# Loads of the first layer regrouped: attention weights right behind the first tile of x, constants and embedding in two parts, the first tile normed alone

## The chip, the cores and the metric

The kernel runs on the eight cores of one Trainium2 chip, one sequence of the batch on each core, with no exchange between cores. The metric is the device time in microseconds (us) of the slowest core. A single execution was profiled for the traces; the times are of other executions.

## The reference

Each core takes x of 1024 tokens by 128 features in float32. The outer function is two residual blocks:

```python
x = x + _layernorm(_L0_attn_ref(_layernorm(x), ...))
x = x + _layernorm(_L0_ffn_ref(_layernorm(x), ...))
```

`_L0_attn_ref` is the part that the change touches. It scales its input by the square root of 128, adds a sinusoidal position embedding and runs four encoder layers. Each layer is: a layer norm with scale and bias, the products q, k and v with biases, linear attention with 16 heads of 8 features (`elu(q)+1` and `elu(k)+1`; the sum over tokens of k times v; a division by q times the sum of k), the product with Wo, a residual; then a second layer norm, a product to 512 features, relu, a product back to 128, a residual. A last layer norm with scale and bias follows. `_L0_ffn_ref` is a gated network with ternary weights: silu times a linear part, two hidden layers of 512 with gelu, and a product down to 128.

## The kernel before, in words

**Tiling.** Activations lie with features on the 128 partitions and tokens along the free axis: `xc` is 128x1024. Work goes by four segments of 256 tokens (s = 0 to 3); two segments are a tile (t = 0, 1) of 512 tokens, which is what one load of x brings. Float32 products are made exact by splitting both sides into a high part in the engine's reduced float32 type and the rest: `whi`/`wlo` for weights, `hhi`/`hlo` for activations. A part called hi is a copy on ScalarE, a part called lo is a subtraction on GpSimd or VectorE. Five engines run programs written out by hand at the end of the function; each is a fixed order, and semaphores alone tie them together. So the place of a call in these lists sets what queues behind it.

**Loads.** SyncE issues all loads of its queue in order (lines 1038 to 1065): both tiles of x (256 KB each, L1055), the embedding `emb` (512 KB, L1056), the bias row of layer 0 (L1052, behind the memset of `br`), then per layer the weights in two pieces: Wq, Wk, Wv and W1 (448 KB, L1046, semaphore `wa_in`) and W2 with Wo (320 KB, L1047, `wb_in`), and at the end of the first batch `fw` (2.8 MB, L1062). ScalarE issues the small vectors `vec` (L1115) and the constants `cst` (L1116, 256 KB: identity, mask of heads, `rowdiff`, centring matrix), each in one piece.

**The start of the kernel, x to the state.** For each segment VectorE takes mean and variance of the tokens (`dve_stats0` L224, `dve_aggregate0` L231), ScalarE the reciprocal root (`act_rs0` L409, L411), VectorE writes the normed tokens (`dve_norm0` L239, into `qp`), TensorE transposes them (`pe_transpose0` L553) and VectorE adds the embedding (`dve_embed` L247), which gives `xc` and raises `x_ready[s]`. In the order before, the statistics of segment 2 stand ahead of the norms of segments 0 and 1, those of segment 3 behind them, and `dve_embed(0)` and `(1)` follow behind those.

**Folding the norm into the weights.** Scale and bias of a layer norm are folded into the weights: `folds` (L275, L276) builds two 128x128 matrices, `pe_fold` (L576) multiplies them with the loaded weights (n = 0: Wq, Wk, Wv, 384 columns; n = 1: W1, 512 columns), `dve_plus` (L282) adds one to part of the bias row, `dve_fold_add` (L290) writes product plus bias back to `wall`. Then `act_qkv_hi` (L416) and `dve_qkv_lo` (L524) or `pool_w_lo` (L519) split them. For layer 0 all of it lies in the start; for the later layers in the shadow of the layer ahead. `dve_row_sums` (L297) and `pool_centre` (L511, L514) centre W2 and Wo; `pe_m` (L667) and the split of W2 need that.

**The norm in the layers.** Per segment: square of `xc` on ScalarE (`act_square` L431) or GpSimd (L506), sum over partitions by a product with ones (`pe_var` L588), logarithm and exponential on ScalarE (L450, L455), then on VectorE `dve_hi` (L313) and `dve_full` (L323, or L320 for the last segment), and `lo` (L330).

**TensorE's order.** Eleven warm-up products (L547), the wait for the constants, transposes 0 and 1, `pe_var(0, 0)`, `pe_fold(0, 0)`, `pe_var(0, 1)`, transposes 2 and 3, `pe_constants` (L560, L561), `pe_fold(0, 1)`, and then layer 0: `pe_var(0, 2)`, the key and value products `pe_kv_hi` (L605, L606) and `pe_kv_lo` (L614), `pe_var(0, 3)` between them, the q products (L630 to L637), the sums of k times v (`pe_kvsum` L647) and so on. `pe_fold(0, 1)` waits for `x_ready[3]`, since its bank holds a transpose.

## Time and profile before

| what | value |
|---|---|
| runs of the kernel before | 198.49, 199.26, 199.49 us; median 199.26 us |
| profiled execution: its own time | 197.69 us |
| profiled execution: span of the slowest core, first to last instruction | 195.9 us |
| spans of the eight cores | 193.2 to 195.9 us |
| instructions of the slowest core | 3057 |
| busy, slowest core: TensorE / VectorE / ScalarE / GpSimd | 174.0 / 144.1 / 126.0 / 73.0 us |
| chain that ended last: TensorE / VectorE / ScalarE / DMA | 66 / 16 / 6 / 5% |

The span is what the trace shows of one core; the time of an execution holds some 1.8 us around it (197.69 against 195.9). All positions below are microseconds from the first instruction of the core named. Engines are PE (TensorE's products; PEld its weight loads), DVE (VectorE), ACT (ScalarE), POOL (GpSimd), SP (SyncE); a name with q is the engine's instruction queue issuing a load. "L588" is a line of the kernel; a float32 product or transpose on TensorE is two instructions, so a transpose of two chunks stands as x4.

### The profile page before, as it was taken

What the parts mean: (1) busy time and instruction counts of PE and PEld (TensorE: products, weight loads), DVE (VectorE), ACT (ScalarE), POOL (GpSimd) and SP (SyncE); (2) the same over time, 40 slices, a digit from 0 to 9 for tenths busy, and PEclk for the clock granted to TensorE, in tenths of its full rate; (3) what the DMA queues carried; (4) which work ended last, traced back from release to release, by engine and by line L of the source; (5) the groups of instructions that cost most, each with busy time, mean ns of one, the idle gap of its engine ahead of it and who ended that gap; (6) DMA issues with size and microseconds to landing.
All of it is one profiled execution on the core that took longest, in us unless ns stands there. A gap on an engine that the chain in (4) does not pass through costs nothing.

```text
span 195.9 us, 3057 instructions; the slowest of 8 cores (193.2 to 195.9 us)
## 1 busy us (share of the span) xinstructions
PE 174.0 (89%) x954; PEld 144.5 (74%) x954; DVE 144.1 (74%) x374; ACT 126.0 (64%) x308; POOL 73.0 (37%) x95
## 2 busy tenths in 40 slices
PE   7269989889999789999999999999489989999970
PEld 8148867679887679887989857899367667888850
DVE  0658887897888898988898877979829656555264
ACT  2134857757787757787786867735436179998461
POOL 8032542708755708655737456100217120000020
PEclk9756999999999999999999999999979999999999
DMA  4999405000005000000000000000000000000012
GB/s 112 274 303 338 159 3 162 0 1 3 0 0 162 5 0 0 0 2 3 0 0 0 3 2 0 0 3 2 3 3 3 0 0 2 0 3 0 0 38 69
DMA packets 2618, 8.13 MB, mean 42 GB/s; under 512 B 420, under 2 KB 932, under 8 KB 2472
## 3 DMA queue, kind: packets, MB, share of 16 engines
q1 hardware_dynamic: 2312, 7.62, 12.3%
q10 hardware_dynamic: 288, 0.28, 0.7%
q8 instruction: 10, 0.16, 0.3%
q14 instruction: 8, 0.07, 0.1%
HBM read 7.38 MB, written 0.52 MB: 40 GB/s over the span
## 4 chain that ended last, share of the span: by engine, by line
PE 66%; DVE 16%; ACT 6%; DMA 5%; issue 4%; POOL 1%; DVEq 0%; SPq 0%; ACTq 0%; POOLq 0%
PE bank L866 8%; PE bank L869 8%; PE bank L588 8%; DMA wall<-wpack 5%; PE bank L576 4%; PE bank L622 4%; PE bank L620 4%; PE bank L621 4%; PE bank L673 4%; PE bank L695 3%; PE bank L656 3%; PE bank L696 3%; PE bank L704 3%; PE bank L647 3%; PE bank L614 2%
## 5 line engine op out<-in xcount | busy, mean ns | idle before, releaser
L330 POOL TENSOR_TENSOR hlo<-hf,hhi 127x256 fp32r<-127x256 f32 x28 | 20.6, 742 | 16.2 <-DVE hf L323 15.4
L519 POOL TENSOR_TENSOR wlo<-wall,whi 128x512 fp32r<-128x512 f32 (+1 forms) x11 | 13.3, 1210 | 23.3 <-ACT whi L416 23.3
L492 ACT ACTIVATE ahi<-bank 128x512 fp32r<-128x512 f32 x32 | 16.5, 604 | 7.3 <-PE bank L704 7.3
L588 PE MATMUL bank<-sq,ones 128*128 128x256 f32 x64 | 19.8, 409 | 1.0 <-ACT sq L431 1.0
L450 ACT ACTIVATE bank<-bank 128x256 f32<-128x256 f32 x32 | 11.7, 365 | 13.7 <-PE bank L588 13.4
L695 PE MATMUL bank<-hhi,whi 128*128 128x256 f32 x64 | 17.5, 308 | 3.3 <-DVE wall L290 3.2
L379 DVE SCALAR_TENSOR_TENSOR alo<-bank,ahi 128x512 fp32r<-128x512 f32 x32 | 19.5, 678 | 0.0
L313 DVE TENSOR_TENSOR hhi<-xc,bank 127x256 fp32r<-127x256 f32 x32 | 13.4, 419 | 6.5 <-ACT bank L455 6.1
L866 PE MATMUL bank<-ahi,fhi 128*128 128x512 f32 x40 | 16.0, 400 | 1.5 <-DVE g L905 0.8
L620 PE MATMUL bank<-ahi,whi 128*128 128x256 f32 (+1 forms) x48 | 16.0, 334 | 0.0
L695 PEld LDWEIGHTS bank<-hhi,whi 128*128 128x128 f32 x64 | 12.0, 188 | 5.1 <-DVE wall L290 3.6
L696 PE MATMUL bank<-hhi,wlo 128*128 128x256 f32 x64 | 15.7, 280 | 0.0
L869 PE MATMUL bank<-alo,fhi 128*128 128x512 f32 x40 | 15.6, 391 | 0.0
L431 ACT ACTIVATE sq<-xc 128x256 f32<-128x256 f32 x27 | 11.0, 415 | 7.0 <-DVE xc L385 3.7
L622 PE MATMUL bank<-alo,whi 128*128 128x256 f32 (+1 forms) x48 | 15.3, 319 | 0.0
L621 PE MATMUL bank<-ahi,wlo 128*128 128x256 f32 (+1 forms) x48 | 15.3, 319 | 0.0
L540 POOL TENSOR_TENSOR flo<-fw,fhi 128x512 fp32r<-128x512 f32 x11 | 13.9, 1281 | 0.0
L588 PEld LDWEIGHTS bank<-sq,ones 128*128 128x128 f32 x64 | 10.8, 197 | 4.0 <-ACT sq L431 2.7
L955 ACT ACTIVATE g<-bank,vec 128x512 f32<-128x512 f32 x16 | 11.5, 719 | 3.3 <-PE bank L869 3.3
L866 PE MATMUL bank<-ghi,fhi 128*128 128x512 f32 x32 | 12.6, 395 | 0.0
L869 PE MATMUL bank<-glo,fhi 128*128 128x512 f32 x32 | 12.6, 392 | 0.0
L455 ACT ACTIVATE bank<-bank 128x256 f32<-128x256 f32 x32 | 11.9, 373 | 0.6
(154 smaller groups left out, 492.3 us busy)
## 6 DMA issues: line engine op xcount, KB each, us to landing
fw<-fpack SPq DMA_DIRECT2D x1, 2816.0 KB, 19.1
wall<-wpack SPq DMA_DIRECT2D x4, 448.0 KB, 7.0
wall<-wpack SPq DMA_DIRECT2D x4, 320.0 KB, 7.4
xt<-x SPq DMA_DIRECT2D x2, 256.0 KB, 5.0
emb<-embed SPq DMA_DIRECT2D x1, 512.0 KB, 7.8
out<-ob SPq DMA_DIRECT2D x4, 128.0 KB, 1.9
cst<-consts ACTq DMA_DIRECT2D x1, 256.0 KB, 6.5
br<-brow SPq DMA_DIRECT2D x4, 3.5 KB
```

The lines of the kernel that those rows point to most:

```text
L330: engine.tensor_tensor(feats(hlo)[:, seg(s)], product, feats(hhi)[:, seg(s)], ALU.subtract).then_inc(lo_done[s], 1)
L379: dve.scalar_tensor_tensor(alo[:, m, tile(t)], bank(4 * t + m), 0.0, ahi[:, m, tile(t)], ALU.max, ALU.subtract).then_inc(rlo_done, 1)
L492: act.activation(ahi[:, m, tile(t)], bank(4 * t + m), ACT.Relu).then_inc(rhi_done, 1)
L540: pool.tensor_tensor(flo[:, w], fw[:, w], fhi[:, w], ALU.subtract).then_inc(flo_done, 1)
L588: pe.matmul(rstd(j, s), ones[:, :], sq[:, seg(s)], start=True, stop=True).then_inc(var_done, 1)
L620: pe.matmul(out_ap, lhi, rhi, start=start, stop=False)
L621: pe.matmul(out_ap, llo, rhi, start=False, stop=False)
L622: return pe.matmul(out_ap, lhi, rlo, start=False, stop=stop)
L695: pe.matmul(o, whi[:, l % 2, w1_cols(m)], hhi[:, seg(s)], start=s % SPT == 0, stop=False)
L696: pe.matmul(o, wlo[:, l % 2, w1_cols(m)], hhi[:, seg(s)], start=False, stop=False)
L866: pe.matmul(out_ap, fhi[:, w], xh, start=start, stop=False)
L869: return pe.matmul(out_ap, fhi[:, w], xl, start=False, stop=stop)
```

## The change

SyncE's order becomes: x tile 0, then Wq, Wk, Wv of layer 0 alone (192 KB, semaphore `wq_in`), the embedding of tile 0 (256 KB), the bias row, x tile 1, the embedding of tile 1, W1 of layer 0 (256 KB, `wa_in[0]`), W2 with Wo, both pieces of layer 1, the bias row of layer 1, `fw`. The constants come in two loads of 128 KB: identity and `rowdiff` (`cst_in`), then mask and centring matrix (`late_in`). `br` is cleared in two memsets. The two fold matrices of layer 0 are built by ScalarE, ahead of its first roots, and not by VectorE; the addition to the bias row of layer 0 and the lo part of its Wq, Wk, Wv go from VectorE to GpSimd. VectorE norms tile 0, adds the fold, embeds tile 0, and only then takes the statistics of tile 1. TensorE makes `pe_fold(0, 0)` ahead of the first transposes. `dve_row_sums(0)` goes behind `plus(dve, 1)`, from between segments 2 and 3 of the norm.

```diff
...
-CI, CM, CR, CC = 0, P, 2 * P, 3 * P
+CI, CR, CM, CC = 0, P, 2 * P, 3 * P
+CNOW = 2 * P
...
     emb = emb.reshape(P, CH, D).transpose(2, 1, 0).reshape(D, T)
-    return np.concatenate([eye, mask, rowdiff, centre], axis=1), np.ascontiguousarray(emb)
+    return np.concatenate([eye, rowdiff, mask, centre], axis=1), np.ascontiguousarray(emb)
...
         wa_in, wb_in, br_in = ([sem(f"{n}{l}") for l in range(L)] for n in ("wa_in", "wb_in", "br_in"))
-        cst_in, vec_in, emb_in, fw_in = sems("cst_in vec_in emb_in fw_in")
+        cst_in, late_in, vec_in, wq_in, fw_in = sems("cst_in late_in vec_in wq_in fw_in")
+        emb_in = [sem(f"emb_in{t}") for t in range(TILES)]
...
             dve = nc.vector
-            if s == 0:
-                dve.wait_ge(emb_in, 16)
+            dve.wait_ge(emb_in[s // SPT], 16)
...
             dve = nc.vector
+            dve.wait_ge(late_in, 16)
+            dve.wait_ge(vec_in, 16)
...
-        def dve_plus(l):
-            dve = nc.vector
-            dve.wait_ge(br_in[l], 16)
-            dve.tensor_scalar(br[:, l % 2, 0:2 * D], br[:, l % 2, 0:2 * D], ident[:, P - 1:P], None, ALU.add).then_inc(plus_done, 1)
+        def plus(engine, l):
+            engine.wait_ge(br_in[l], 16)
+            engine.tensor_scalar(br[:, l % 2, 0:2 * D], br[:, l % 2, 0:2 * D], ident[:, P - 1:P], None, ALU.add).then_inc(plus_done, 1)
...
             dve.wait_ge(kvsum_mm, l + 1)
+            if l == 0:
+                dve.wait_ge(late_in, 16)
...
             act.activation(r, r, ACT.Exp, scale=-0.5, bias=0.5 * math.log(D)).then_inc(rs0_done, 1)
+        def act_folds0():
+            act = nc.scalar
+            act.wait_ge(vec_in, 16)
+            act.wait_ge(cst_in, 16)
+            for fold, s, b in ((fold1, VS1, VB1), (fold2, VS2, VB2)):
+                act.activation(fold[:, 0, 0:P - 1], rowdiff[:, 0:P - 1], ACT.Identity, scale=vec[:, s:s + 1])
+                act.activation(fold[:, 0, P - 1:P], vec[:, b:b + 1], ACT.Copy).then_inc(fold_in, 1)
...
-        def dve_qkv_lo(l):
-            dve = nc.vector
-            dve.wait_ge(qkvhi_done, l + 1)
-            dve.tensor_tensor(wlo[:, l % 2, OQ:OW1], wall[:, l % 2, OQ:OW1], whi[:, l % 2, OQ:OW1], ALU.subtract).then_inc(qkvlo_done, 1)
...
             pe.wait_ge(f_const, 1)
+            pe.wait_ge(late_in, 16)
...
             half = (w.stop - w.start) // 2
-            pe.wait_ge(wa_in[l], 16)
+            pe.wait_ge(wq_in if l == 0 and n == 0 else wa_in[l], 16)
...
                         sp.wait_ge(qkvlo_done, l - 1)
-                    sp.dma_start(wall[:, l % 2, 0:OW2], wpack[:, l * WCOLS:l * WCOLS + OW2]).then_inc(wa_in[l], 16)
+                    if l == 0:
+                        sp.dma_start(wall[:, 0, OW1:OW2], wpack[:, OW1:OW2]).then_inc(wa_in[0], 16)
+                    else:
+                        sp.dma_start(wall[:, l % 2, 0:OW2], wpack[:, l * WCOLS:l * WCOLS + OW2]).then_inc(wa_in[l], 16)
...
-                for t in range(TILES):
+                def load_x(t):
                     sp.dma_start(xt[:, t * TC:(t + 1) * TC, :], x[:, t * TC * D:(t + 1) * TC * D].rearrange("p (c d) -> p c d", d=D)).then_inc(x_in[t], 16)
-                sp.dma_start(emb[:, :], embed).then_inc(emb_in, 16)
+                def load_embed(t):
+                    sp.dma_start(emb[:, tile(t)], embed[:, tile(t)]).then_inc(emb_in[t], 16)
+                load_x(0)
+                sp.dma_start(wall[:, 0, 0:OW1], wpack[:, 0:OW1]).then_inc(wq_in, 16)
+                load_embed(0)
...
                 load_bias(0)
+                load_x(1)
+                load_embed(1)
                 load_weights(0)
+                load_weights(1)
+                sp.wait_ge(br_set, 2)
                 load_bias(1)
-                load_weights(1)
...
                 pool.memset(ones[:, :], 1.0).then_inc(ones_set, 1)
-                pool.memset(br[:, :, :], 0.0).then_inc(br_set, 1)
+                pool.memset(br[:, 0, :], 0.0).then_inc(br_set, 1)
...
                 pool.memset(hlo[:, :].bitcast(F32), 0.0).then_inc(set_done, 1)
+                pool.memset(br[:, 1, :], 0.0).then_inc(br_set, 1)
...
                 pool.memset(eps[:, :], EPS_LN)
+                pool.wait_ge(cst_in, 16)
+                plus(pool, 0)
                 pool_final_shift()
-                pool.wait_ge(cst_in, 16)
+                pool_qkv_lo(0)
...
                 act.dma_start(vec[:, :], vecs).then_inc(vec_in, 16)
-                act.dma_start(cst[:, :], consts).then_inc(cst_in, 16)
+                act.dma_start(cst[:, 0:CNOW], consts[:, 0:CNOW]).then_inc(cst_in, 16)
+                act.dma_start(cst[:, CNOW:CCOLS], consts[:, CNOW:CCOLS]).then_inc(late_in, 16)
                 act.preload_act_table_set("natural_log_exp_and_others")
-                for s in range(SEGS):
-                    act_rs0(s)
+                act_folds0()
+                act_rs0(0)
+                act_rs0(1)
+                act_qkv_hi(0)
...
                 act_square(0, 1)
+                act_rs0(2)
+                act_rs0(3)
...
                     act_rstd(2 * l, 0)
-                    if l == 0:
-                        act_qkv_hi(0)
...
                 dve_aggregate0(1)
-                dve_stats0(2)
...
                 dve_norm0(1)
+                dve_fold_add(0, 0)
+                dve_embed(0)
+                dve_embed(1)
+                dve_stats0(2)
...
                 dve_aggregate0(3)
-                dve_embed(0)
-                dve.wait_ge(cst_in, 16)
-                dve.wait_ge(vec_in, 16)
-                folds(dve, 0)
-                dve_plus(0)
-                dve_embed(1)
...
                 dve_norm0(3)
-                dve_fold_add(0, 0)
...
                         dve_hi(0, 0)
+                        dve_full(0, 0)
...
                         dve_embed(3)
-                        dve_qkv_lo(0)
-                        dve_full(0, 0)
...
                     dve_low_max(old[3:])
-                    if l == 0:
-                        dve_row_sums(0)
...
                     if l == 0:
-                        dve_plus(1)
+                        plus(dve, 1)
+                        dve_row_sums(0)
...
                         folds(dve, 2)
-                        dve_plus(2)
+                        plus(dve, 2)
...
                         folds(dve, 3)
-                        dve_plus(3)
+                        plus(dve, 3)
...
                 pe.wait_ge(cst_in, 16)
+                pe_fold(0, 0)
...
                 pe_var(0, 0)
-                pe_fold(0, 0)
...
                 pe_transpose0(3)
```

## Rows read from the trace of the kernel before

**Rows 1.** The view of all cores: span and mean granted TensorE clock.
```profile
core 0: 195.9 us, clock 0.964
...
core 2: 195.2 us, clock 0.990
...
core 4: 195.6 us, clock 0.990
```

**Rows 2.** First L605 product on cores 0, 4, 2 (timeline of PE: start, us, what).
```profile
18.56 0.47 PE L605 MATMUL bank<-whi,hhi 128*128 128x256 f32 x1
...
18.30 0.47 PE L605 MATMUL bank<-whi,hhi 128*128 128x256 f32 x1
...
15.97 0.47 PE L605 MATMUL bank<-whi,hhi 128*128 128x256 f32 x1
```

**Rows 3.** Chain that ended last, core 0, first 18 us (start, us, what).
```profile
2.83 10.03 DMA wall<-wpack
12.91 1.65 PE bank L576 x4
...
15.41 0.85 PE bank L553 x4
...
16.91 1.57 PE bank L576 x4
```

**Rows 4.** Busy time in two stretches, core 0; PEclk is the granted clock.
```profile
7.50:12.90 5.40, 2.33 (x6) 1.08 (x6) 4.69 (x23) 2.16 (x8) 1.64 (x4) 0.52 1.03 267
12.90:17.50 4.60, 4.59 (x16) 4.19 (x17) 2.51 (x7) 1.49 (x4) 0.00 (x0) 0.50 1.05 351
```

**Rows 5.** Timeline of VectorE, core 0 (start, us, what, idle before).
```profile
4.42 0.87 DVE L224 BATCH_NORM_STATS2 st<-xt 128x6 f32<-128x128 f32 x4 [4.42 <-DMA xt<-x]
...
7.42 0.49 DVE L224 BATCH_NORM_STATS2 st<-xt 128x6 f32<-128x128 f32 x2 [1.84 <-DMA xt<-x]
7.83 1.10 DVE L239 TENSOR_SCALAR qp<-xt,mv,rs 128x128 f32<-128x128 f32 x4
...
10.34 0.35 DVE L282 TENSOR_SCALAR br<-br,cst 128x256 f32<-128x256 f32 x1
...
10.94 1.25 DVE L239 TENSOR_SCALAR qp<-xt,mv,rs 128x128 f32<-128x128 f32 x4
14.59 0.56 DVE L290 TENSOR_TENSOR wall<-bank,br 128x384 f32<-128x384 f32 x1 [2.40 <-PE bank L576]
15.06 0.41 DVE L313 TENSOR_TENSOR hhi<-xc,bank 127x256 fp32r<-127x256 f32 x1
15.87 0.85 DVE L247 TENSOR_TENSOR xc<-bank,emb 128x256 f32<-128x256 f32 x2 [0.40 <-PE bank L553]
...
20.61 0.81 DVE L297 TENSOR_REDUCE rsum<-wall 128x5 f32<-128x640 f32 x1
...
24.00 1.40 DVE L282 TENSOR_SCALAR br<-br,cst 128x256 f32<-128x256 f32 x1
```

**Rows 6.** Loads, core 0: KB and us from issue to landing; SyncE's issue of the embedding.
```profile
emb<-embed SPq DMA_DIRECT2D x1, 512.0 KB, 7.8
...
cst<-consts ACTq DMA_DIRECT2D x1, 256.0 KB, 6.5
...
1.63 0.42 SPq L1056 DMA_DIRECT2D emb<-embed  x1
```

**Rows 7.** Timeline of ScalarE, core 0.
```profile
5.48 0.20 ACT L409 ACTIVATE rs<-mv 128x2 f32<-128x2 f32 x1 [2.56 <-DVE mv L231]
...
28.06 0.37 ACT L480 ACTIVATE bank<-bank 128x256 f32<-128x256 f32 x1 [2.19 <-PE bank L656]
```

**Rows 8.** Timeline of GpSimd, core 0.
```profile
4.67 0.62 POOL L254 TENSOR_SCALAR kbc<-ones,vec 128x128 f32<-128x128 f32 x1 [0.31 <-DMA vec<-vecs]
...
21.87 1.26 POOL L514 TENSOR_TENSOR wall<-wall,rsum 128x640 f32<-128x640 f32 x1
23.97 1.28 POOL L519 TENSOR_TENSOR wlo<-wall,whi 128x512 fp32r<-128x512 f32 x1 [0.84 <-ACT whi L416]
```

**Rows 9.** First statistics on VectorE, core 4.
```profile
6.63 0.87 DVE L224 BATCH_NORM_STATS2 st<-xt 128x6 f32<-128x128 f32 x4 [6.63 <-DMA xt<-x]
```

## The prediction, written before the changed kernel had run

> **What bounds the kernel now.** I read the view of all cores first, then the places of one marker on three cores, then the chain of waits of the slowest core up to that marker, and the timelines of the engines beside it.
>
> Cores 0, 2 and 4 span 195.9, 195.2 and 195.6 us [rows 1]. My marker is the first key/value product of layer 0 (L605): from there on TensorE has steady work. It starts at 18.56 on core 0, 18.30 on core 4 and 15.97 on core 2 [rows 2]. Subtracting gives what follows the marker: 177.3, 177.3 and 179.2 us. So the start of the kernel differs by 2.6 us between cores, the rest by some 2 us, and the slowest core is whichever has the largest sum. Two thirds of the span are not touched by this change; the question is how much earlier the marker comes, on which cores, and whether it reaches the end. Behind the marker the work of one core hangs together from layer to layer, so I take a shift there one for one.
>
> On core 0 the chain up to the marker is a wait for the weights, landed at 2.83 + 10.03 = 12.86, and then TensorE without a gap: the fold product 12.91 to 14.56, a variance to 15.41 (0.85), four transpose instructions to 16.26 (0.85), the constants to 16.91 (0.65), the second fold product 1.57 [rows 3], and one variance. TensorE is busy 4.59 of the 4.60 us from 12.9 to 17.5, at granted clock 0.50, its lower level of 1.2 GHz; before that it was busy 2.33 of 5.40 us [rows 4]. So most of the 5.7 us between 12.9 and the marker is work that only waited for the weights, and nearly all of it runs at the lower clock.
>
> **The loads.** SyncE's queue takes its bytes mostly in order. On core 0 tile 0 of x (256 KB) has landed at 4.4 and tile 1 (512 KB in all) at 7.4, since the statistics start then [rows 5]; the embedding (1024 KB) at 1.63 + 7.8 = 9.4 [rows 6]; the weights (1472 KB) at 12.9 [rows 3]. I read the new landings off this line by bytes ahead, estimates all: Wq, Wk, Wv (448 KB) 6.6; first half of the embedding (704) 8.2; the bias row with it; tile 1 of x (960) 9.2, so 1.8 later than now; second half of the embedding (1216) 10.9; W1 (1472) 12.9 as before. The constants land 6.5 us after an issue near 1.2, at 7.7 [rows 6]. Their first half is bounded by 4.4 (with tile 0) and 7.7; I take 6.0, the middle, as the rings share. SyncE issues three loads more at about 0.42 each [rows 6], but no longer waits for the whole memset of the bias row, and bytes, not issues, are behind these landings: nothing. ScalarE issues one more load, ahead of a table load, and is idle for 2.56 us until 5.48 [rows 7]: nothing.
>
> **Tile 0, core 0, new order.** ScalarE builds the fold matrices from 6.0: two short activations of 0.20 [rows 7] and two of 127 columns, between 0.20 and the 0.37 of 256 columns [rows 7]. Pipelined that is 0.6 to 0.8; the first matrix is there at 6.5. The roots follow, so the norm can start at about 7.2 where it starts at 7.83 now [rows 5], and takes 1.10: done 8.3. GpSimd adds to the bias row: 0.62 for 128 columns [rows 8], so some 1.2 for 256, against 0.35 on VectorE [rows 5]; from 6.2 to 7.4, ahead of its use at 8.3: nothing. If the bias row landed 0.9 later it would begin to cost. Its final shift (0.62) and the lo part of the weights, up to 1.0, by the 1.28 for 512 columns [rows 8], lie beside VectorE's statistics; the key products need that part only 5 us later. The fold product starts at 6.6 and takes 0.8 (higher clock) to 1.65 (as now), so it is done by 8.3 either way. Fold addition (0.56) and two embeddings (0.85 [rows 5]), pipelined 1.2, bring VectorE with the charge of 0.15 below to 9.6, and tile 1 of x, landed at 9.2, is hidden.
>
> Here a rule weighs against the edit. VectorE's addition to the bias row takes 0.35 alone and 1.40 when GpSimd's subtraction (23.97 to 25.25) runs beside it [rows 5, 8]; the norm beside GpSimd's fold takes 1.25 and not 1.10 [rows 5]. In the sum I charge the norm of tile 0 with 0.15, from the nearer row. The Trainium skill (GPSIMD Engine Reference, section 1, Specifications) says that GpSimd's SBUF interfaces are shared with VectorE and collide with its two-port modes and two-input instructions. By the skill alone the two GpSimd additions beside the norm would cost more, up to 1 us, and the gain would be that much smaller.
>
> **Tile 1, core 0.** From the first statistics to the first root 5.48 - 4.42 = 1.06 [rows 5, 7], roots 0.45, norm 1.25, hi and full of segment 0 (0.41 each, pipelined 0.7), embeddings 0.85 [rows 5]: 4.3 in all, so `x_ready[3]` at 9.6 + 4.3 = 13.9. W1 is there at 12.9. The variances, transposes and constants (0.85 + 0.85 + 0.85 + 0.65) are done in the gaps before. The marker then needs the second fold product and one variance: 4 x 0.43 + 0.85 = 2.55 at the lower clock, 1.3 at the higher (half). Marker at 16.5 or 15.2 against 18.56: 2.1 or 3.4 us earlier. At the lower clock the products right behind the marker also run at half speed, where now the clock is back at 17.5: eight of them at 0.12 more each, 0.9. I take a gain of 2.2 for core 0, ends 1.2 and 3.4.
>
> **Core 4 and core 2.** On core 4 tile 0 of x lands at 6.63 [rows 9], 2.2 later than on core 0. Its whole new chain hangs on that tile and not on W1. Its first root is possible at 6.63 + 1.06 = 7.7, but stands behind the fold matrices; with the constants' first half at 7.3 (an estimate, with the late tile) those are done at 8.1 and the norm starts at 8.5. VectorE is through tile 0 2.4 later, as on core 0, at 10.9; `x_ready[3]` at 15.2, marker at 16.5 to 17.8 against 18.30. I take 1.3, ends -0.4 (with the 0.9) and 1.8. Core 2 has its marker at 15.97 already; the same chain from earlier landings gives 14.2 to 15.4, I take 1.2.
>
> **Row sums.** The sums leave their place between segments 2 and 3, where `hi` of segment 3 starts at about 21.5 behind a root, right when the sums are done (20.61 + 0.81 [rows 5]): nothing gained there. They now follow the bias addition. But GpSimd then waits for them, so its subtraction no longer collides: 0.35 + 0.81 in place of 1.40, 0.25 gained on every core, on the path, since key parts and their sums queue behind. What is late next is GpSimd's centring: sums ready near 25.1, a small product, 1.26 [rows 8], done 26.7; ScalarE copies W2 (0.64, an estimate from the 0.37 of half that width) by 27.4, and its next work waits until 28.06 [rows 7]. Margin 0.7: nothing.
>
> **The sum.** Core 0: 195.9 - 2.2 - 0.25 = 193.5. Core 4: 195.6 - 1.3 - 0.25 = 194.1. Core 2: 195.2 - 1.2 - 0.25 = 193.8. Slowest 194.1, 1.8 less. The profiled execution took 197.69, so 195.9 on its scale; the median run took 199.26, 1.57 more; a rest as long as core 2's (179.2) on a core that starts as late as core 0 would give that much. I take the difference to the median: 199.26 - 1.8 = 197.5 us.
>
> **Rivals.** (1) *The lower clock eats it.* TensorE's work up to 13.9 is spread thin; now, with 2.33 of 5.40 us busy, the clock stayed at 0.5 and came back only after 4.6 us without a gap [rows 4]. If it comes back 4.6 us after 13.9, at 18.5, core 0 gains 1.2, core 4 nothing, core 2 about 0.3; the slowest core falls by 0.5: 198.7 us. Against: the stretch before 13.9 has about 5 us of work in the 7 us from 6.6, thicker than now. The Trainium skill (TensorE: Matmul & The Clock Gate, What's actually happening) has throttled as the default and activity releasing it; what that makes of the time is this rival. Chance 0.22.
>
> (2) *Tile 1 of x comes too late: slower.* 448 KB more stand ahead of it. The place is the first statistics of segment 2, with all of VectorE's order behind it. At the lower clock the marker stands 4.3 + 2.55 = 6.9 behind the landing, so it decides from 11.7 on. If the tile landed where the weights land now, 12.9, the marker would be at 19.8, 1.2 later, less 0.25: 200.2 us. For it: the last 448 KB took 3.5 us here, the 512 KB before them only 2.0. Against: 960 KB are less than the 1024 that land at 9.4. Chance 0.08.
>
> (3) *No effect at the end.* The early stage is not the limit on the core that is slowest, or a first tile as on core 4 falls with a long rest: within 0.8 us, 198.7 to 199.3. Chance 0.08. That the program does not do what the change says I exclude: each wait has its own semaphore.
>
> My forecast, a gain of 1 to 3.3 us, has 0.62.
>
> **Numbers.** A measurement here tells 0.5%, about 1.0 us, from nothing. Forecast 0.62 counts as faster, with 0.04 of rival 1. Rival 1's rest, rival 3 and a little of rival 2 are within 0.5%: 0.26. Slower 0.08. The range reaches down to a gain of 3.3 (core 0 at the higher clock, and no late first tile) and up to rival 1 and the edge of rival 2: 196.0 to 199.7.
>
> **What would show it.** Right: the first fold product at 6.5 to 8 and the marker at 15 to 17.5 on core 0; statistics of segment 2 starting behind the embeddings with no wait for x; L282 at 24 down to 0.35; the distance from marker to end shorter by 0.25. Wrong: a wait for x or for the bias row longer than 0.5; a granted clock of 0.5 up to 18 or later; ScalarE waiting for centring ahead of L480; or the marker 2 us earlier on core 0 and the time unchanged, which would mean that the rest of some core, not the start, sets the end.

## The result, and the profile after

| what | before | after |
|---|---|---|
| median of 12 runs each, same chip | 198.87 us | 200.16 us |
| ratio after / before, 95% interval | | 1.0071 [1.0048, 1.0094] |
| slowest core's span, profiled execution | 195.9 us (core 0) | 198.7 us (core 7) |

The change makes the kernel 0.7% slower, some 1.3 us. I had forecast 197.5 us with a range up to 199.7 and 0.08 for slower: wrong in sign, and the time is outside the range. One of the twelve executions of the kernel before (214.25 us) was in a slower state of the chip; the ratios, and the spans averaged over executions further down, leave such executions out.

The view of all cores, of the changed kernel:

```profile
core 0: 196.2 us, clock 0.973
core 1: 196.3 us, clock 0.956
core 2: 194.7 us, clock 0.971
core 3: 197.3 us, clock 0.965
core 4: 196.0 us, clock 0.954
core 5: 196.9 us, clock 0.956
core 6: 196.7 us, clock 0.964
core 7: 198.7 us, clock 0.957
```

Against [rows 1], core 0 hardly moved, and another core is now the slowest. Core 0 shows first what I had reasoned about. TensorE and VectorE on core 0, timeline (start, us, what, idle before and what ended it):

```profile
6.46 0.89 PE L585 MATMUL bank<-wall,fold 128*128 128x192 f32 x4 [0.97 <-ACT fold L424]
...
13.82 2.04 PE L585 MATMUL bank<-wall,fold 128*128 128x256 f32 x4
15.66 1.06 PE L597 MATMUL bank<-sq,ones 128*128 128x256 f32 x2
16.16 0.77 PE L614 MATMUL bank<-whi,hhi 128*128 128x256 f32 x1
```

```profile
7.07 1.40 DVE L241 TENSOR_SCALAR qp<-xt,mv,rs 128x128 f32<-128x128 f32 x4 [1.50 <-ACT rs L415]
...
9.63 0.86 DVE L226 BATCH_NORM_STATS2 st<-xt 128x6 f32<-128x128 f32 x4
```

The first fold product starts at 6.46, the norm at 7.07, the statistics of tile 1 at 9.63 without a wait, the second fold product at 13.82 and the marker (the first key/value product, now L614) at 16.16, against 18.56 [rows 2]. On this core the chain that I had worked out up to the marker held within 0.4 us, though weights and tile 1 landed 1.1 and 1.5 sooner than I had them. Yet its span did not fall: from the marker to the end it took 177.3 us before and 180.0 after. On core 7 the working did not hold. The chain that ended last, core 7:

```profile
1.16 7.82 DMA cst<-consts
...
9.07 0.40 ACT fold L423
...
9.85 0.09 ACT fold L424
9.95 0.10 ACT rs L413
10.07 0.21 ACT rs L415
10.31 0.36 DVE qp L241 x2
...
12.83 2.07 PE bank L597 x4
14.91 1.12 PE bank L561 x4
...
16.78 2.04 PE bank L585 x4
18.82 0.85 PE bank L597 x2
19.68 0.21 PE bank L614
```

The first half of the constants lands at 8.98, ScalarE builds the fold matrices, takes the roots, and only then can VectorE norm tile 0, 3.2 us later than on core 0. Its timeline has that idle time by name, and the loads of core 7 (KB, us from issue to landing) show the landings behind it:

```profile
5.99 0.87 DVE L226 BATCH_NORM_STATS2 st<-xt 128x6 f32<-128x128 f32 x4 [5.99 <-DMA xt<-x]
10.31 1.12 DVE L241 TENSOR_SCALAR qp<-xt,mv,rs 128x128 f32<-128x128 f32 x4 [3.17 <-ACT rs L415]
```

```profile
cst<-consts ACTq DMA_DIRECT2D x2, 128.0 KB, 8.1
...
wall<-wpack SPq DMA_DIRECT2D x1, 192.0 KB, 7.6
```

The two halves of the constants take 8.1 us in the median, the first 7.8, where the whole took 6.5 on core 0 before [rows 6] and 5.2 on core 7. All eight cores of the changed kernel show this wait of VectorE for the roots, 1.13 to 3.56 us long, and none shows one for tile 1 of x. And the clock, core 7, by stretch (the last three columns are granted clock, DMA share, GB/s):

```profile
2.00:8.00 6.00, 3.14 (x19) 2.95 (x18) 1.15 (x8) 1.28 (x1) 2.40 (x5) 0.95 0.80 192
8.00:13.00 5.00, 2.64 (x9) 1.98 (x10) 2.69 (x9) 2.52 (x11) 2.06 (x3) 0.50 0.99 290
13.00:18.00 5.00, 4.90 (x15) 3.62 (x16) 4.20 (x19) 2.48 (x10) 2.84 (x7) 0.50 1.12 364
18.00:21.20 3.20, 3.20 (x13) 2.84 (x13) 1.27 (x4) 0.96 (x3) 0.68 (x1) 0.52 0.92 324
```

It stays at 0.5, the level of 1.2 GHz, until 21.1, two microseconds past the marker. So one core is not the kernel, and I read the same points on all eight. Means over the cores, us, from each core's timeline of one profiled execution:

| kernel | constants land (first part) | tile 1 of x lands | norm, tile 0 | norm, tile 1 | second fold product | marker | key/value sums end |
|---|---|---|---|---|---|---|---|
| before | 7.05 | 6.85 | 7.28 | 10.41 | 15.51 | 16.93 | 25.30 |
| after | 7.70 | 9.56 | 9.02 | 12.94 | 15.59 | 17.76 | 26.30 |

Such means move from one execution to the next. In the seven traces with the loads of the changed kernel (this one and six of experiments below) the constants land at 6.6 to 7.8, the weights at 6.4 to 7.6 and tile 1 at 9.4 to 9.8; in the four with the loads of before, the constants at 7.05 to 7.2 and tile 1 at 6.6 to 7.0. So tile 1 is clearly later, by 2.7 us; the constants came no sooner for being halved, and in this execution 0.65 later.

The second fold product starts at nearly the same time in both, 15.51 and 15.59. All that the early weights gained (before, it queued behind weights landing at 11.4 on the mean) was lost by tile 1's norm, 2.5 us later. Of these, 1.7 are there already at the norm of tile 0, which waits for the roots. From that product to the marker the changed kernel then takes 2.17 where the kernel before takes 1.42, because the clock comes back at 18.7 on the mean, 0.9 behind the marker, and not at 15.6, 1.4 ahead of it. From the marker to the end of the sums of k times v it takes 0.17 more, though the moved row sums gave 0.33 (below). Behind that point nothing differs by design: on every core of both kernels the gated network begins 115.7 to 116.2 us after those sums. The mean of the eight spans is 1.7 us longer in this pair of executions; 1.0 of it is there at the end of the sums, the rest comes in the gated network, of which the last section speaks.

### The profile page after: what moved, and what is told of

The parts are those of the page before. It is cut to its first block, busy times and chain, and to the rows that moved or that the text cites. A ratio compares the mean times of both kernels' runs of the same rounds, so it can differ in the third digit from the quotient of the medians.

```text
span 198.7 us, 3066 instructions; the slowest of 8 cores (194.7 to 198.7 us)
## 1 busy us (share of the span) xinstructions
PE 176.0 (89%) x954; PEld 145.4 (73%) x954; DVE 142.7 (72%) x368; ACT 126.7 (64%) x312; POOL 74.7 (38%) x98
## 4 chain that ended last, share of the span: by engine, by line
PE 66%; DVE 17%; ACT 7%; issue 4%; DMA 4%; POOL 0%; ACTq 0%; DVEq 0%
PE bank L597 8%; PE bank L875 8%; PE bank L878 8%; DMA cst<-consts 4%; PE bank L631 4%; PE bank L629 4%; PE bank L630 4%; PE bank L682 3%; PE bank L704 3%; PE bank L585 3%; PE bank L665 3%; PE bank L705 3%; PE bank L713 3%; PE bank L656 3%; DVE xt L834 2%
## 5 line engine op out<-in xcount | busy, mean ns | idle before, releaser
L532 POOL TENSOR_TENSOR wlo<-wall,whi 128x512 fp32r<-128x512 f32 (+1 forms) x12 | 14.2, 1188 | 23.6 <-ACT whi L429 23.6
L463 ACT ACTIVATE bank<-bank 128x256 f32<-128x256 f32 x32 | 11.7, 366 | 14.6 <-PE bank L597 14.3
L704 PE MATMUL bank<-hhi,whi 128*128 128x256 f32 x64 | 17.5, 307 | 3.3 <-DVE wall L292 3.2
L548 POOL TENSOR_TENSOR flo<-fw,fhi 128x512 fp32r<-128x512 f32 x11 | 13.9, 1278 | 0.0
L585 PE MATMUL bank<-wall,fold 128*128 128x192 f32 (+1 forms) x32 | 9.7, 418 | 4.7 <-ACT fold L424 4.6
```

The lines of the kernel that those rows point to most:

```text
L585: last = pe.matmul(bank(fold_bank(l, n))[:, k * half:(k + 1) * half], (fold1, fold2)[n][:, l % 2, :], wall[:, l % 2, w.start + k * half:w. ...
L704: pe.matmul(o, whi[:, l % 2, w1_cols(m)], hhi[:, seg(s)], start=s % SPT == 0, stop=False)
```

## The experiments

All ratios are against the kernel before, run on the same chip, with 95% intervals. Four causes were open: the low clock; the loads; ScalarE's fold matrices ahead of the roots; the order of the work. The letters in the recorded expectations are each text's own and name different theories in different texts. Means over the cores are from each core's timeline of one profiled execution. Where the mean span is given, it is over all eight cores and all executions, against the kernel before measured with it.

**1. Roots first; roots first and the fold step behind tile 0.**

```diff
-                act_folds0()
                 act_rs0(0)
                 act_rs0(1)
+                act_folds0()
```

> The changed kernel with ScalarE's roots of tile 0 (segments 0 and 1) ahead of its fold matrices; nothing else. Theory A (the chain of tile 0 hung on the constants, because the roots stood behind the fold matrices): on cores where the first constants land long after tile 0 of x, the first norm starts at landing of tile 0 + 1.6 us and not 1.3 us behind the constants, so 1.5 to 2.5 us earlier; but the transposes still wait for the identity in the same constants and for the fold product, so the marker (first key product) comes only 0.5 to 1 us earlier: 0.3 to 0.8 us below the changed kernel, 199.5 on the scale where that one is 200.2. Rival B (the loads themselves are late and all of the chain hangs on them): under 0.3 us. Rival C (the low clock, not the order): the marker is earlier, the time is not.

Measured: 199.22 us, 1.0058 [1.0027, 1.0088], hardly apart from 1.0071. The norm of tile 0 starts at 6.46 on the mean, 2.6 sooner, but tile 1's at 12.69, only 0.25 sooner. VectorE and GpSimd, core 7 of this run, show where the gain stopped:

```profile
5.44 1.11 DVE L241 TENSOR_SCALAR qp<-xt,mv,rs 128x128 f32<-128x128 f32 x4 [0.37 <-ACT rs L415]
9.48 0.56 DVE L292 TENSOR_TENSOR wall<-bank,br 128x384 f32<-128x384 f32 x1 [2.93 <-POOL br L284]
...
8.44 0.94 POOL L284 TENSOR_SCALAR br<-br,cst 128x256 f32<-128x256 f32 x1 [4.03 <-DMA br<-brow]
```

The fold's add stands ahead of the embeddings and waits 2.93 us for GpSimd's addition to the bias row, which had itself waited for the row to land. On four cores it is this wait (2.0 to 2.9 us), on the other four one for the fold product (1.2 to 4.3 us). The second kernel moves that too:

```diff
                 pe_transpose0(1)
+                pe_fold(0, 0)
...
-                dve_fold_add(0, 0)
                 dve_embed(0)
                 dve_embed(1)
+                dve_fold_add(0, 0)
...
                 act_square(0, 1)
+                act_qkv_hi(0)
```

> The kernel of the first run of this call (roots first), and besides the fold of tile 0's stretch moved off its chain: TensorE transposes tile 0 ahead of the fold product, VectorE embeds ahead of the fold addition, ScalarE squares ahead of the hi part of the weights. Theory A: the chain of tile 0 is then norm, transpose, embed, and waits only for x and the identity; marker 1 to 1.5 us earlier than in the changed kernel, time 0.8 to 1.5 us below it. Rival B (loads): the marker still hangs on the constants, at most 0.7 us of which comes through. Neither expects it slower.

Measured: 199.15 us, 1.0054 [1.0028, 1.0080]. Tile 1's norm at 12.14, marker 16.85, 0.9 sooner. On seven of eight cores VectorE now waits for the first embedding to land. By the times the place of the fold matrices and of the fold step is worth 0.1 to 0.2%, less than the intervals can tell.

**2. Attention weights from an array of their own.**

```diff
-                sp.dma_start(wall[:, 0, 0:OW1], wpack[:, 0:OW1]).then_inc(wq_in, 16)
+                sp.dma_start(wall[:, 0, 0:OW1], wqkv).then_inc(wq_in, 16)
```

> The changed kernel with Wq, Wk, Wv of layer 0 read from an array of their own (192 KB in one piece of memory) and not as 1536-byte pieces 24 KB apart. Theory B (these pieces are slow to fetch: in the trace a packet of 1536 bytes took about 175 ns in the first 6 us where one of 2048 bytes took 120 to 135, and everything in the rings behind them is late): their packets fall to 90 to 100 ns, weights and first constants land 0.7 to 1.5 us earlier on most cores (mean of the first constants 7.8 down to 6.8), and the time falls by 0.7 to 1.5 us. Rival (eight cores share a fixed bandwidth in this stretch, whatever the pieces): packets stay above 150 ns, landings within 0.3, time unchanged.

Measured: 200.36 us, 1.0111 [1.0078, 1.0143]: not better. What was expected of the load itself did come: its packets take 96 ns on the mean where they took 165 in the first 8 us of the changed kernel, and constants and weights land at 6.47 and 6.00 on the mean, against 7.70 and 7.45 there and 6.6 and 6.4 in the earliest of the other traces with these loads. Tile 1 lands at 9.18, still late. So the load itself is quicker with its rows together, by this one trace, but the time does not come back with it.

**3. Warm-up products in the gaps of the start**, in the changed kernel and in the kernel before.

```diff
-WARM_UP, KEEP_WARM = 11, 8
+WARM_UP, KEEP_WARM = 19, 8
...
                 pe_fold(0, 0)
+                pe_warm_up(3)
                 pe_transpose0(0)
                 pe_transpose0(1)
+                pe_warm_up(3)
                 pe_var(0, 0)
                 pe_var(0, 1)
+                pe_warm_up(3)
```

> The changed kernel with 17 more idle products on TensorE: 19 and not 11 at the start, 3 behind the first fold product, 3 behind the transposes of tile 0, 3 behind its variances. Theory C (the low clock through the second fold product and the first key products costs 1 us and more): the granted clock falls later or comes back before 14 us on most cores, distance from the marker to the fourth hi product falls from 3.9 to 3.0 us on those cores, time 0.7 to 1.5 us below the changed kernel. Rival: the clock stays at 0.5 as before and the extra products, 0.4 each at that level, only delay: 0 to 0.5 us slower.

Measured: 197.87 us, 0.9976 [0.9950, 1.0002]: 0.95% off the changed kernel's 1.0071, more than expected. The windows of core 7 again, for this run:

```profile
2.00:8.00 6.00, 6.00 (x35) 6.00 (x35) 1.42 (x10) 2.73 (x9) 2.40 (x5) 1.00 0.87 172
8.00:13.00 5.00, 4.43 (x33) 3.98 (x31) 3.72 (x17) 2.14 (x9) 3.64 (x6) 1.00 0.94 269
13.00:18.00 5.00, 4.17 (x28) 3.66 (x27) 3.91 (x14) 2.30 (x7) 1.87 (x4) 1.00 1.12 354
```

The clock does not fall on any core; from the second fold product to the marker it is 1.18 us and not 2.17. The kernel before, with products behind transposes 0 and 1 and behind the first variance:

```diff
-WARM_UP, KEEP_WARM = 11, 8
+WARM_UP, KEEP_WARM = 19, 8
...
+                pe_warm_up(3)
                 pe_var(0, 0)
+                pe_warm_up(6)
                 pe_fold(0, 0)
```

> The kernel before, with 17 more idle products on TensorE: 19 and not 11 at the start, 3 behind the transposes of tile 0, 6 behind its first variance. Control for the run of the changed kernel with 17 more (about 1% faster than the changed kernel). Theory C1 (the low clock costs the changed kernel more than the kernel before, since its chain behind tile 1 runs later than where the clock comes back): before gains less, 0 to 0.6 us, ratio 0.997 to 1.000. Rival C2 (the low clock costs both the same, and the change is slower for another reason): before gains as much, 1.0 to 2.0 us, ratio 0.990 to 0.995; then the clock is not what the change lost by.

Measured: 197.60 us, 0.9940 [0.9917, 0.9963], faster than both. By the ranges set beforehand this falls to the rival: the low clock costs the kernel before nearly as much. The products take 0.60% off the kernel before and 0.95% off the changed one. The difference, 0.35%, would be half of the 0.71%, but it is smaller than its own uncertainty (about 0.4%); that the changed kernel loses more to the low clock rests on the traces, where the clock comes back behind the marker and not ahead of it. The rest, 0.9976 against 0.9940, is 0.36%, with an uncertainty as large (0.35%).

**4. The fold step behind, with warm-up products**, on the second kernel of experiment 1.

```diff
-WARM_UP, KEEP_WARM = 11, 8
+WARM_UP, KEEP_WARM = 17, 8
...
+                pe_warm_up(3)
                 pe_fold(0, 0)
+                pe_warm_up(3)
                 pe_var(0, 0)
                 pe_var(0, 1)
+                pe_warm_up(4)
```

> The changed kernel with roots first, the fold behind transposes, embeddings and squares (as the fourth run of the first call), and 16 more idle products: 17 at the start, 3 behind the transposes of tile 0, 3 behind the fold product, 4 behind the variances. Theory A (order) and C (clock) both true: clock at the higher level through the start, marker mean 15.5, ratio to the kernel before 0.990 to 0.995. If the order is worth nothing once the clock is up: like the changed kernel with idle products alone, 0.9976.

Measured: 197.91 us, 0.9966 [0.9941, 0.9991], short of what was expected: the order adds nothing clear once the clock is up. Tile 0 is normed at 5.49, but tile 1 only at 11.89. On six of eight cores VectorE waits for the first embedding in between, as on core 5:

```profile
8.72 0.76 DVE L248 TENSOR_TENSOR xc<-bank,emb 128x256 f32<-128x256 f32 x2 [2.45 <-DMA emb<-embed]
```

**5. Constants ahead of the vectors**, without and with the warm-up products, on the kernels of 1 and 4.

```diff
-                act.dma_start(vec[:, :], vecs).then_inc(vec_in, 16)
                 act.dma_start(cst[:, 0:CNOW], consts[:, 0:CNOW]).then_inc(cst_in, 16)
+                act.dma_start(vec[:, :], vecs).then_inc(vec_in, 16)
```

> As the fourth run of the first call (roots first, fold behind), with ScalarE's first two loads exchanged: the first half of the constants ahead of the small vectors. In all traces so far the n-th load of ScalarE's queue lands 0.1 to 0.3 us behind the n-th load of SyncE's (vectors with tile 0 of x, constants with what follows it), whatever their bytes. Theory D (both queues are served packet by packet, 128 packets each): the first constants now land with tile 0 of x, 4 to 5 us on most cores in place of 7.4, the vectors with the attention weights; transposes start 1 to 2 us earlier, marker 0.5 to 1 us earlier than in that run, ratio to before 1.000 to 1.004 with the low clock as it is. Rival (served by bytes): the constants land near 5.5 to 6.5 and tile 0 of x some 0.5 later; time unchanged at 1.005.

Measured: 199.39 us, 1.0040 [1.0014, 1.0066]; marker 16.80, as in the second kernel of experiment 1.

> The run above and the 16 idle products together: roots first, fold behind, constants first, clock kept up. If order, landings and clock each cost what I think: marker near 14.5 to 15 on most cores, 1.5 to 2.5 us below the kernel before, ratio 0.988 to 0.993. If the last tile's landing (tile 1 of x, 8 to 10.7 us) sets the marker instead: no better than the second run of this call.

Measured: 198.52 us, 0.9994 [0.9965, 1.0024], against 0.9966 in experiment 4. The constants now land 0.17 us behind tile 0 of x on each core, at 4.98 and 5.76 on the mean and not at 7.60 and 6.70, and no time is gained: with the roots first and the fold step behind, the landing of the constants is no longer what bounds.

**6. The row sums alone**, in the warmed kernel before: `dve_row_sums(0)` moved behind the bias addition of layer 1, as in the change.

```diff
-                    if l == 0:
-                        dve_row_sums(0)
...
                         dve_plus(1)
+                        dve_row_sums(0)
```

> The kernel before with warm-up products in the gaps of the start, as in the run before_warm, and with the row sums of the maps' inputs put behind the add of the second segment's last term (the only piece of the changed kernel's late half). The kernel before with the warm-up alone stood at 0.994 of before. Theory A (the row sums lay on the path: the stretch from the last high part of segment 3 to the end of the key-value products shrank from 5.41 to 5.08 us in the changed kernel): the same 0.33 us go here, 0.15%, so the ratio is about 0.992, the end of the key-value products 0.3 us earlier against their marker than in before_warm. Rival (that stretch shortened for another reason, the smaller share of the changed kernel's late work that was left): the stretch stays at about 5.4 us and the ratio at 0.994.

Measured: 197.47 us, 0.9938 [0.9913, 0.9963]. The stretch from the last high part of segment 3 to the end of the key/value sums shrinks from 5.41 to 5.08 us on every core, as in the changed kernel; VectorE on core 2:

```profile
23.46 0.35 DVE L282 TENSOR_SCALAR br<-br,cst 128x256 f32<-128x256 f32 x1
23.72 0.82 DVE L297 TENSOR_REDUCE rsum<-wall 128x5 f32<-128x640 f32 x1
```

The addition takes 0.35 and not 1.40 [rows 5]. This part of the change is a gain of 0.3 us in the trace; the times, 0.13 us apart, are too coarse to tell it. The mean span agrees with a gain: 1.46 us shorter than the kernel before, where it was 0.94 without the move (each uncertain by 0.2). It is the fastest kernel of this study by its median.

**7. The order alone**, loads as before: tile 0 is normed and embedded ahead of the statistics of tile 1, roots 2 and 3 behind the squares.

```diff
-                dve_stats0(2)
                 dve_norm0(0)
                 dve_norm0(1)
-                dve_stats0(3)
-                dve_aggregate0(2)
-                dve_aggregate0(3)
                 dve_embed(0)
...
                 dve_embed(1)
+                dve_stats0(2)
+                dve_stats0(3)
+                dve_aggregate0(2)
+                dve_aggregate0(3)
```

> The kernel before with nothing but the order of the start changed: the first tile of x gets its variance, root, norm and embeddings alone, ahead of the statistics of segments 2 and 3 and of the second tile's norm. The loads, the constants in one piece and the place of every fold step stay. Theory A (order alone is a small gain where the constants land with the first tile of x, as nothing of tile 1 stands ahead of tile 0's norm): the norm of tile 0 starts 0.5 us sooner than before on cores whose first tile lands with the constants, the marker comes 0.2 to 0.5 us sooner, ratio 0.997 to 0.999. Rival B (half of the remaining 0.35% of the change's loss sits in this order: tile 1's statistics wait behind tile 0 and its norm is then the late one): marker the same or 0.2 us later, ratio 1.001 to 1.003.

Measured: 198.64 us, 1.0001 [0.9978, 1.0024]. Tile 0's norm comes 1.1 sooner, tile 1's 1.4 later (11.82), the marker 0.2 later. By itself this order is neither gain nor loss; the mean span is the same within 0.25 us. The fold step stays where it was in this run.

**8. The loads alone**, order of all work as before. The loads are issued as in the changed kernel, with their semaphores and waits, save that the bias row, and tile 1 behind it, wait for the whole memset: tile 1 is issued at 2.84 and not at 2.53. The core of it:

```diff
+                load_x(0)
+                sp.dma_start(wall[:, 0, 0:OW1], wpack[:, 0:OW1]).then_inc(wq_in, 16)
+                load_embed(0)
                 sp.wait_ge(br_set, 1)
                 load_bias(0)
+                load_x(1)
+                load_embed(1)
                 load_weights(0)
-                load_bias(1)
                 load_weights(1)
+                load_bias(1)
...
-                act.dma_start(cst[:, :], consts).then_inc(cst_in, 16)
+                act.dma_start(cst[:, 0:CNOW], consts[:, 0:CNOW]).then_inc(cst_in, 16)
+                act.dma_start(cst[:, CNOW:CCOLS], consts[:, CNOW:CCOLS]).then_inc(late_in, 16)
```

> The kernel before with nothing but the loads of the changed kernel: constants in two parts, attention weights behind the first tile of x, the second tile behind the first row of biases, embeddings in two parts, the rest of the first layer's weights behind them. Every engine's order of work stays. Theory A (the loads carry the loss: the constants and the second tile land later, the fold step can't gain in its old place): the marker comes 0.3 to 0.8 us later, ratio 1.003 to 1.006. Rival B (the loads cost nothing by themselves, the loss comes of the fold product ahead of the transposes and the low clock that follows): ratio 0.998 to 1.001.

Measured: 200.44 us, 1.0111 [1.0085, 1.0136]. This is the decisive run: the loads alone cost 1.1%, more than the whole change, and beyond what I expected of either theory; the mean span is 1.95 us longer. VectorE on core 5, where the kernel before started this norm at 5.99 (there tile 0, too, landed 2.4 us sooner):

```profile
6.41 0.87 DVE L226 BATCH_NORM_STATS2 st<-xt 128x6 f32<-128x128 f32 x4 [6.41 <-DMA xt<-x]
...
10.72 0.49 DVE L226 BATCH_NORM_STATS2 st<-xt 128x6 f32<-128x128 f32 x2 [3.16 <-DMA xt<-x]
11.13 1.10 DVE L241 TENSOR_SCALAR qp<-xt,mv,rs 128x128 f32<-128x128 f32 x4
```

In this order one statistic of tile 1 stands ahead of the norm of tile 0, so tile 1's landing sets everything, and on all eight cores VectorE waits for it, 1.7 to 5.1 us: it lands at 9.84 on the mean against 6.85, the norm is at 10.27 against 7.28, the marker at 19.20 against 16.93. The weights are there at 7.6 and are first used at 14.1. The changed kernel, with the rest of its edits, wins 1.4 us of these 2.3 back: what norming tile 0 alone buys is mostly to be rid of a wait that the loads made.

**9. The same loads, and the weights' load alone, in the warmed kernel before.** The second has only this:

```diff
+                load_x(0)
+                sp.dma_start(wall[:, 0, 0:OW1], wpack[:, 0:OW1]).then_inc(wq_in, 16)
+                load_x(1)
                 sp.dma_start(emb[:, :], embed).then_inc(emb_in, 16)
```

> The same loads in the kernel before with its warm-up products (before_warm, 0.994). Theory A: the 0.3% between the warmed kernels is the loads', ratio 0.996 to 0.998, tile 1 of x landing 2 us later than in before_warm and the norm of segment 2 waiting for it. Rival B: 0.994 as before_warm, and the 0.3% comes of the changed order of work.

> The kernel before with its warm-up products and one load changed: the first layer's attention weights as a load of their own between the two tiles of x. Theory A (the small strided rows of the weights push what is behind them): constants land about 0.8 us later than in before_warm and tile 1 1.5 to 2 us later, the marker 0.5 us later, ratio 0.996 to 0.998. Rival B (the landings are covered): 0.994, or 0.993 if the fold product, free of its wait for the 786 KB load, lets the second tile's transposes go sooner.

Measured: 201.08 us, 1.0135 [1.0105, 1.0165], and 199.87 us, 1.0074 [1.0047, 1.0102], against 0.9940 without these loads. Both are worse than the theory of the loads had it, and the chain of core 5 of the first says why:

```profile
2.83 6.94 DMA xt<-x
...
13.01 1.22 PE bank L593 x2
14.22 2.56 PE bank L551 x12
16.79 1.28 PE bank L581 x4
```

The fixed warm-up products fit the gaps of the old landings. With the late tile the clock had fallen first, and the products (L551), at half speed, stand on the path for 2.56 us. So these two runs overstate the loads, and only the landings are read from them. With only the weights between the two tiles of x, constants land at 7.83 against 7.18 and tile 1 at 8.78 against 6.95, as expected (0.8 and 1.5 to 2 us later).

**10. Tile 1 of x ahead of the weights.** In the kernel of experiment 4:

```diff
                 load_x(0)
+                load_x(1)
                 sp.dma_start(wall[:, 0, 0:OW1], wpack[:, 0:OW1]).then_inc(wq_in, 16)
                 load_embed(0)
...
-                load_x(1)
                 load_embed(1)
```

> The changed kernel with the fold parts behind and warm-up products (the run behind_warm, 0.9966), where only the order of the loads is changed: the second tile of x is issued ahead of the attention weights instead of behind them. Theory A (the weights ahead of tile 1 cost the rest of the loss): tile 1 lands about 2 us sooner, the norm of segment 2 starts 0.5 to 1 us sooner on the cores where it waited for its tile, ratio 0.994 to 0.995. Rival (the landing of tile 1 is covered by the embeddings of tile 0 on VectorE): no difference, 0.9965 within 0.001; and if the weights, now third, are late for the fold product, slower, 0.998.

Measured: 198.38 us, 0.9967 [0.9932, 1.0002], the same as experiment 4. Tile 1 lands at 6.29, 3.4 sooner, but its norm starts at 12.68 and not at 11.89: tile 0's embedding is now pushed later in its turn (9.57 against 8.56), and with it everything behind it on VectorE. Core 0:

```profile
10.32 0.76 DVE L248 TENSOR_TENSOR xc<-bank,emb 128x256 f32<-128x256 f32 x2 [3.38 <-DMA emb<-embed]
```

The landing that bounds was moved, not removed. The second kernel puts both tiles of x and the first embedding ahead of the weights, and the fold product behind the transposes of tile 1; it also has the roots first and warm-up products:

```diff
                 load_x(0)
+                load_x(1)
+                load_embed(0)
                 sp.dma_start(wall[:, 0, 0:OW1], wpack[:, 0:OW1]).then_inc(wq_in, 16)
-                load_embed(0)
...
                 pe_transpose0(3)
+                pe_fold(0, 0)
...
                 dve_norm0(3)
+                dve_fold_add(0, 0)
```

> The changed kernel with both tiles of x first in SyncE's queue, then the first embeddings, then the attention weights; the fold product behind the transposes of segments 2 and 3 and its add behind segment 3's norm, roots ahead of ScalarE's parts of the fold; warm-up products in the gaps. Theory A (what is left of the loss beside the clock is the late landing of the second tile of x, which the weights push from 5.6 to 8.5 us in the kernel before to 7.7 to 11.4): tile 1 lands by 8.5 us again, the marker comes 0.3 to 0.6 us sooner than in the changed kernel with warm-up (16.3), and the ratio falls below 0.9976, to about 0.994. Rival (tile 1's landing isn't what bounds, but the constants that gate the roots): the ratio stays between 0.996 and 0.998.

Measured: 200.97 us, 1.0116 [1.0087, 1.0146]. Tile 1 lands at 6.60 and is normed at 10.74, as in the kernel before, and yet the marker is at 18.20. The chain of core 6:

```profile
13.49 0.67 PE bank L585 x4
...
14.18 0.57 DVE wall L292
...
14.77 0.53 ACT whi L429
...
15.38 1.00 POOL wlo L532
...
17.23 1.14 PE bank L585 x4
18.37 0.85 PE bank L597 x2
19.23 0.21 PE bank L614
```

The fold step, put last, became the path: add, high part and low part, one behind the other, with TensorE waiting, and the clock at 0.5 again from 18.2 to 21.6. This run does not test the loads; it shows that the early fold step has a value too, if it costs no landing.

## Why the prediction was wrong

**The landings: the step that failed.** I read them "off this line by bytes ahead", a line of core 0. Constants: "6.0, the middle, as the rings share", with 7.7 as the upper bound; measured 7.70 on the mean (6.6 to 7.8 over the traces with these loads), 5.74 on core 0 and up to 8.98. This term starts the chain of tile 0, and so the whole sum. Tile 1 of x: 9.2; measured 9.56 on the mean and up to 10.7, while core 0 had it at 7.66. The weights: 6.6; measured 7.45 on the mean, 5.45 on core 0. What the line left out is that the bytes themselves came slower: from 2 to 8 us the cores moved 246 GB/s on the mean before and 198 after (191 with the loads alone, 245 in the warmed kernel before; 237 to 246 in all four traces with the loads of before, 191 to 206 in all seven with the new ones), the DMA engines about as busy, 0.90 and 0.86. A line in bytes supposes a rate that does not depend on which load stands there; for this one it did.

**One core for eight.** I took core 0 of before as the case, with late landings: its tile 1 came at 7.40, the mean at 6.85, its weights at 12.86, the mean at 11.4. Its gain to the marker (2.2, measured 2.40) was there, and at that size only there. For core 2 I took 1.2 "from earlier landings"; its tile 0 came at 7.53 in this execution and its marker at 17.48, 1.5 later than before. For core 4 I took 1.3; the marker is at 17.73 against 18.30, 0.6. The bound for the slowest core must come from the worst landing times, not from those of one core.

**The shift taken one for one.** I wrote that behind the marker I take a shift one for one. On core 0 the marker came 2.40 sooner and the span grew by 0.3: this is the sign of being wrong that I had named last. The low clock behind the marker took 0.7 of it by the end of the sums of k times v, and the gated network took 55.0 us there and not 53.0. The distance from marker to end, which was to shrink by 0.25, grew by 2.7 on this core.

**The norm of tile 0** "can start at about 7.2": 7.07 on core 0, 9.02 on the mean. The wait is the one I named, roots behind fold matrices behind constants, and in the changed kernel it is the only wait above 0.5 us that VectorE shows between the landing of tile 0 and the norm of tile 1, on every core. But taking it away (experiment 1) gave only 0.1%: the bias row, the fold product and the embedding stand behind it, and each takes over when the one ahead is freed.

**Where the gain went.** Right: with early weights the second fold product is bound by `x_ready[3]`, 13.9 forecast, the product at 13.82 on core 0. What I did not compare is tile 1's norm before and after on the other cores: 10.41 against 12.94 on the mean. Order alone puts it 1.4 later, harmless, since the old weights cover it; the late norm of tile 0, behind the constants, puts it later still. So the second fold product, whose chain before began at the landing of the weights, started no sooner behind tile 1's norm.

**The clock, rival 1.** Its mechanism came in full: 0.5 beyond the marker on five of eight cores, back at 18.7 on the mean against my 18.5. I gave it 0.22 and priced it as a smaller gain (198.7), because I held the landings fixed. The runs price it at 0.95% of the changed kernel, 0.60% of the kernel before. The argument against it, "thicker than now", was true and did not help: on core 0 TensorE is busy 4.69 of the 7.3 us from 6.6 to 13.9, near the 5 of 7 forecast and more than the 2.33 of 5.40 before, and the clock fell all the same, at 11.6. On core 7 it is 3.54 of the same 7.3 us. I had also read the clock of the kernel before as back at 17.5 on core 0; it came back at 17.9. The Trainium skill (TensorE: Matmul & The Clock Gate, What's actually happening) puts the penalty of the ramp below 1% of a typical span; 0.60 and 0.95% agree with it.

**Rival 2**, tile 1 too late, had 0.08 and a price of 200.2 us, the number that came. That is chance: its mechanism was not there in the changed kernel. The tile landed at 7.7 to 10.7, never at the 11.7 from which I had it decide, and on all eight cores VectorE found it there. With the old order (experiment 8) its landing does decide. A late start of tile 0 and the low clock, which I had kept apart, go together in the changed kernel; how much of the loss each makes is not settled.

**The small terms.** Addition on GpSimd: 1.2 forecast, 0.93 to 1.05 measured, hidden as said until the roots go first (experiment 1). Its start was wrong: I had the bias row land with the embedding, at 8.2, and yet began the addition at 6.2. It began at 7.34 on core 0, after a wait of 2.94 for the row, and at 9.18 on core 7; it stayed hidden because the norm was late too. ScalarE's wide activations: 0.40, just over the upper end. The norm beside GpSimd: 1.40 on core 0 against 1.25 charged, so the collision was 0.30 and not 0.15, nor the 1 us of the other bound; on cores 5 and 7 the norm took 1.12. Row sums: 0.25 forecast, 0.33 measured. Centring: 0.7 of margin forecast. It came closer, on core 7:

```profile
28.24 0.63 ACT L429 ACTIVATE whi<-wall 128x512 fp32r<-128x512 f32 x1 [1.42 <-POOL wall L527]
29.20 0.37 ACT L493 ACTIVATE bank<-bank 128x256 f32<-128x256 f32 x1 [0.33 <-PE bank L665]
```

ScalarE waits 1.42 us for the centring, one of my signs of being wrong, but after it still waits 0.33 for TensorE, on every core: nothing lost, with 0.3 to spare.

**What stays open.** With the clock held up, the changed kernel and two variants stand at 0.9976, 0.9966 and 0.9967, the kernel before at 0.9940 and 0.9938. Their profiled executions do not show the 0.3%: marker 16.16 against 16.27 in the first pair, key/value sums at 24.21 against 24.63. The spans say it differently: on the mean over all cores and executions, experiment 4 and the second kernel of experiment 5 are 0.88 and 0.99 us shorter than the kernel before, as much as the warmed kernel before (0.94), while experiment 3 is 0.54 shorter (each uncertain by 0.15 to 0.3). What the first two lack in time is then that their slowest core stands further from the mean. The loads are the part that costs when alone, but no run removes them from the changed order with the clock up, so which part these 0.3% belong to is not settled.

## What to carry to other kernels

Before moving a load forward, list what it is moved past, on every core, and ask what the first use of that load will then wait for; here the weights landed 4 us sooner and the tile behind them 2.7 us later, and the stage needed both. Check each wait behind the first one too: here the bias row, the first embedding and tile 1 stood ready to take its place. Read landings on all cores, since the slowest sets the time, and take no landing from bytes alone. Where TensorE works with gaps at the start, put cheap products into them first: that gave 0.6% and changed no data flow, but their number fits one set of landings only (experiment 9).

## What the runs showed that I had not expected

**Loads of two queues land in pairs.** The n-th load of ScalarE's queue mostly lands 0.15 to 0.35 us behind the n-th of SyncE's, whatever the bytes: the whole constants with tile 1 of x before (7.05 and 6.85), their half with the weights after (7.70 and 7.45), the half put first 0.17 behind tile 0 of x (experiment 5). It holds for 340 of the 368 pairs of all seventeen traces; in the other 28 ScalarE's load is later, by up to 2.46 us (experiment 2, core 0). Halving the constants bought nothing. That the queues share row by row, so that rows half as long but as many gain nothing, is how I read it, and not shown. The Trainium skill (DMA: Bandwidth & Descriptors, Queues, rings and completion order) has each DMA engine take turns between the queues, which fits.

**The rate of the early loads.** 246 against 198 GB/s in the same six microseconds at nearly the same share of busy engines. An array of its own for the weights gave 209, hardly above the 191 to 206 of the other traces with these loads. Why it falls is not shown.

**The end of the kernel has a spread of its own.** From the start of the gated network to the end it takes 53.0 to 55.0 us, in both kernels, and the time goes with when the clock falls near its start: 53.0 to 53.3 us on the cores where it falls 1.0 to 1.3 us after that start, 54.8 to 55.0 where it falls from 0.5 before to 0.3 after it. This spread of 2 us is nearly as large as that of the start (the sums of k times v end within 2.6 us of each other before, 2.8 after), and it hides on one core what the start gained.
